# Out projection and FFN of layers 0, 2 and 3 in one block per pair, final state stored by chunk

**Trace summary.** How to read it: one execution, slowest core, us unless ns; L and a number is a source line. 1 busy time by engine, 2 the same in 40 slices (tenths; PEclk the granted TensorE clock), 3 DMA queues, 4 the chain that set the end, 5 groups by cost and what they waited for, 6 DMA issues and landing times. The chain is left out here.

```text
span 5582.1 us, 40667 instructions
## 1 busy us (share of the span) xinstructions
PE 4992.1 (89%) x14608; PEld 2387.3 (43%) x14608; DVE 3249.5 (58%) x3537; ACT 2119.0 (38%) x2860; POOL 2237.7 (40%) x1181
## 2 busy tenths in 40 slices
PE   8998779989868899958889998999999989899897
PEld 4443224467636444423334443444444434465343
DVE  1663358845457322249998998999899412114222
ACT  1563520045333211136665665666566211112111
POOL 1004220000022000039998998999999402002020
PEclk9898889999989999979999999999999999999898
DMA  2001030000010121141126447445544200000101
GB/s 72 1 1 38 29 130 34 12 31 1 8 33 1 38 72 68 49 114 37 40 59 168 131 134 173 131 134 143 159 134 132 99 30 0 23 1 8 38 0 60
DMA packets 172631, 358.22 MB, mean 64 GB/s; under 512 B 18510, under 2 KB 52430, under 8 KB 168334
## 3 DMA queue, kind: packets, MB, share of 16 engines
q1 hardware_dynamic: 164366, 327.82, 19.5%
q0 software_dynamic: 8064, 27.80, 1.4%
HBM read 299.98 MB, written 55.57 MB: 64 GB/s over the span
## 5 line engine op out<-in xcount | busy, mean ns | idle before, releaser
L2663 POOL TENSOR_TENSOR l2scan_h<-l2scan_dtx,l2scan_Bb 128x1024 f32<-128x1024 f32 x512 | 1199.6, 2362 | 72.2 <-DMA l2scan_Bb<-l_ssm 52.5
L2567 PE MATMUL l2scan_yp<-l2scan_h,ident 128*128 128x512 f32 x2048 | 984.0, 615 | 136.1 <-POOL l2scan_h L2688 123.6
L2632 ACT ACTIVATE l2scan_ring<-l2scan_dt,l2scan_A 128x512 f32<-128x512 f32 x1024 | 661.2, 681 | 507.6 <-DVE l2scan_h L2744 401.2
L2567 PEld LDWEIGHTS l2scan_yp<-l2scan_h,ident 128*128 128x128 f32 x2048 | 393.0, 195 | 663.5 <-issue 485.4
L2557 PE MATMUL l2scan_low_z<-state,l2scan_Wz 128*128 128x512 f32 x1024 | 485.4, 607 | 3.5 <-DMA l2scan_Wz<-l_attn_in_z 3.5
L2688 POOL TENSOR_TENSOR l2scan_h<-l2scan_h,l2scan_Cb 128x1024 f32<-128x1024 f32 x192 | 452.7, 2358 | 13.4 <-DVE l2scan_h L2733 5.8
L2228 PE MATMUL l2in_acc<-state,l2in_W 128*128 128x512 f32 x1024 | 444.3, 594 | 11.8 <-DMA l2in_W<-l_attn_in_x 11.8
L2744 DVE TENSOR_TENSOR l2scan_h<-l2scan_ring,l2scan_Cb 128x1024 f32<-128x1024 f32 (+1 forms) x384 | 394.4, 1041 | 46.3 <-DMA l2scan_Cb<-l_ssm 41.2
L2733 DVE TENSOR_TENSOR_SCAN l2scan_ring<-l2scan_ring,l2scan_carry,l2scan_h 128x512 f32<-128x512 f32 x320 | 392.7, 1273 | 0.0
L2733 DVE TENSOR_TENSOR_SCAN l2scan_ring<-l2scan_ring,l2scan_h 128x512 f32<-128x512 f32 x320 | 373.3, 1212 | 10.2 <-POOL l2scan_h L2663 10.2
L2354 PE MATMUL l2scan_oacc<-l2scan_oy,l2scan_oW 128*128 128x512 f32 x768 | 353.2, 592 | 1.1 <-DMA l2scan_oy<-l_y 1.1
(11 more groups left out here) (463 smaller groups left out, 7638.4 us busy)
## 6 DMA issues: line engine op xcount, KB each, us to landing
l2scan_oy<-l_y SPq DMA_DIRECT2D x192, 512.0 KB
l2scan_Wz<-l_attn_in_z SPq DMA_DIRECT2D x64, 512.0 KB, 3.6
l2scan_oW<-l_attn_out_w SPq DMA_DIRECT2D x192, 128.0 KB
l_xc<-l2in_xc SPq DMA_DIRECT2D x16, 1024.0 KB
l2scan_xc<-l_xc SPq DMA_DIRECT2D x64, 256.0 KB, 5.1
l2scan_Bb<-l_ssm SPq DMA_DIRECT2D x32, 512.0 KB, 8.3
l2scan_Cb<-l_ssm SPq DMA_DIRECT2D x32, 512.0 KB, 25.1
l_y<-l2scan_zs SPq DMA_DIRECT2D x64, 256.0 KB, 4.8
```

The lines of the kernel that those rows point to most:

```text
L2567: last = t.matmul(yp[:, :], K.ident[:, :], h[:, st % SLOTS, j, :], start=g == 0 and j == 0, stop=g == NSG - 1 and j == SGR - 1)
L2632: a.activation(bank(st, j), dt[:, q % 2, :], ACT.Exp, scale=A[:, ct, n:n + 1]).then_inc(dA_ok, 1)
L2663: g_.tensor_tensor(h[:, st % SLOTS], dtx[:, None, :].to_broadcast([P, SGR, NT]), Bb[:, g * SGR:(g + 1) * SGR, :], ALU.mult).then_inc(dBx_o ...
```

**Starting point.**

- median of three runs: 5585.18 us (5584.5 to 5586.26)
- the profiled execution: 5583.94 us, span 5582.1 us
- TensorE matmul busy: 4992.1 us, 89% of the span
- VectorE, ScalarE, GpSimd busy: 3249.5, 2119.0, 2237.7 us
- granted TensorE clock, mean: 0.944
- between out projection and FFN of layer 3, 5194 to 5231 us: TensorE busy 18.11 of 37 us, granted clock 0.59
- moved by DMA: 358.22 MB

**Task.**

```python
def _layernorm(x, axis=-1, eps=1e-05):
    m = jnp.mean(x, axis=axis, keepdims=True)
    v = jnp.var(x, axis=axis, keepdims=True)
    return (x - m) / jnp.sqrt(v + eps)
...
# L0: out projection; FFN of 16 heads on permuted features
    return out @ Wo_w.T + Wo_b
    ...
    t = t[:, perm].reshape(b * l, h, d)
    t = jax.nn.gelu(jnp.einsum('bhd,hdm->bhm', t, up), approximate=False)
    t = jnp.einsum('bhm,hmd->bhd', t, down).reshape(b * l, h * d)[:, unperm]
...
# L2: out projection of 2048 channels; dense FFN with int4 weights
    return jnp.einsum('bdl,hd->blh', y, out_proj_w)
    ...
    y = x[:, perm] @ w.T
    return y + bias
...
# L3: out projection of 256 channels; dense FFN plus routed LoRA
    return jnp.einsum('bqd,dc->bqc', out, Wo) + bo
    ...
    probs = softmax(x @ router_W.T + router_b)
    w = top-8 probabilities of 15, added up by expert_map over 8 experts
    h = jnp.einsum('btd,erd->bter', x, A)
    return x @ base_W.T + base_b + jnp.einsum('bter,eor->bto', h * w[..., None], B) * 2.0
...
    x = _layernorm(x + attn(x)); x = _layernorm(x + ffn(x))    # for each of the four layers
```

**Patch.** Out projection and FFN of layers 0, 2 and 3 share a block, one norm object that counts 8 chunks, and six PSUM banks; each engine runs the code of the first and then of the second. Norm steps of the first stage's last chunk come at places in the second's first chunk. In layer 2 all norms, in layer 3 those of the FFN, are folded: GpSimd adds the two remaining tiles, and TensorE sums one. Layer 2's out projection has two weight buffers for three. Layer 3's router for chunk 0 runs within the out projection. The store block goes; each chunk is stored when scaled, the last in four parts.

```diff
+class Pair:
+    def __init__(self, s, K, nz, folded):
+        self.ln = LayerNorm(s, K, nz, 2 * CHUNKS, CHUNKS, folded)
+        self.bank = s.ps("bank", [P, 6, NT])
+    def run(self, nc, a, b):
+        a.then, b.ahead = b, a
+        with nc.Block() as block:
...
+            @block.gpsimd
+            def _(g):
+                a.gpsimd(g)
+                b.gpsimd(g)
+                a.gpsimd_work(g)
+                b.gpsimd_work(g)
+
+            @block.tensor
+            def _(t):
+                a.tensor(t)
+                b.tensor(t)
...
 class LayerNorm:
     def chunk(self, i):
-        return self.z[:, i % self.nz] if self.nz else cols(self.K.X, i)
+        return self.z[:, i % self.nz] if self.nz and i >= self.in_place else cols(self.K.X, i % CHUNKS)
...
     def v_scale(self, v, i, link, out):
         v.wait_ge(self.rstdok, i + 1)
-        r = self.stats[:, 1:2, :].to_broadcast([P, KT, NT])
-        v.tensor_tensor(out, self.chunk(i), r, ALU.mult).then_inc(self.done, 1)
+        n = self.scales if i == self.total - 1 else 1
+        r = self.stats[:, 1:2, :].to_broadcast([P, KT // n, NT])
+        for q in range(n):
+            ks = slice(q * KT // n, (q + 1) * KT // n)
+            v.tensor_tensor(out[:, ks], self.chunk(i)[:, ks], r, ALU.mult).then_inc(self.done, 1)
...
     def g_sums(self, g, i, z_ok, before):
...
+        g.tensor_tensor(a, a, b, ALU.add).then_inc(self.halved, 1)
+        g.wait_ge(self.halved, self.halves(i) + 3)
+        g.tensor_tensor(a[:, 0], a[:, 0], a[:, 1], ALU.add).then_inc(self.summed, 1)
...
     def t_mean(self, t, i):
...
+        n = 1 if self.folds[i] else 2
+        for j in range(n):
+            last = t.matmul(self.stats[:, 0, :], self.K.mean_w[:, :], self.part[:, j], start=j == 0, stop=j == n - 1)
+        last.then_inc(self.mean, 1)
...
 class DenseLN:
     def tensor(self, t):
...
-                if i == CHUNKS - 1:
+                if self.final() and i == CHUNKS - 1:
                     for k in self.TILE_SUMS_AT.get(m, ()):
                         self.ln.t_mean_tile(t, k, self.acc_free, i * KT)
...
 class L0Ffn(DenseLN):
+            else:
+                t.wait_ge(self.ahead.acc_free, CHUNKS * KT - 2 + 2 * q)
...
 class L2Out(DenseLN):
-        self.W = s.sb("W", [P, 3, CT, P])
+        self.W = s.sb("W", [P, self.RING, CT, P])      # RING = 2
...
 class L3Out(ThinLN):
+    def t_after(self, t, i, m):
+        if i == 2 and m == 4:
+            self.then.r.t_score(t, 0)
+        if i == 2 and m == 6:
+            self.then.r.t_logits(t, 0)
+        if i == 3 and m == 1:
+            self.then.r.t_turn(t, 0)
...
 class L3Ffn(DenseLN):
+        to = self.out.rearrange("(k p) (c t) -> c p k t", p=P, c=CHUNKS)
+        for i in range(CHUNKS - 1):
+            e.wait_ge(self.ln.done, self.first + i + 1)
+            e.dma_start(to[i], cols(self.K.X, i)).then_inc(self.K.out_stored, 16)
+        for q in range(self.STORES):
+            ks = slice(q * KT // self.STORES, (q + 1) * KT // self.STORES)
+            e.wait_ge(self.ln.done, self.first + CHUNKS - 1 + q + 1)
+            e.dma_start(to[CHUNKS - 1][:, ks], cols(self.K.X, CHUNKS - 1)[:, ks]).then_inc(self.K.out_stored, 16)
...
     def t_start(self, t):
-        self.r.t_first(t)
         t.wait_ge(self.ab_in, 32)
         t.wait_ge(self.spread_ok, 1)
+        t.wait_ge(self.ahead.acc_free, CHUNKS * KT)
```

More of the change, by code:

```diff
@@ L92, with __init__ @@
     PARTS, LAST_PARTS = 2, 4
-    def __init__(self, s, K, nz=2):
-        self.s, self.K, self.nz = s, K, nz
+    def __init__(self, s, K, nz=2, chunks=CHUNKS, in_place=0, folded=()):
+        self.s, self.K, self.nz, self.total, self.in_place = s, K, nz, chunks, in_place
+        self.folds = [i in folded for i in range(chunks)]
+        self.scales = 1
         self.z = s.sb("z", [P, nz, KT, NT]) if nz else None
@@ L111, in chunk, with halves @@
     def chunk(self, i):
-        return self.z[:, i % self.nz] if self.nz else cols(self.K.X, i)
+        return self.z[:, i % self.nz] if self.nz and i >= self.in_place else cols(self.K.X, i % CHUNKS)
+    def halves(self, i):
+        return sum(6 if f else 4 for f in self.folds[:i])
     def parts(self, i):
-        n = self.LAST_PARTS if i == CHUNKS - 1 else self.PARTS
+        n = self.LAST_PARTS if i == self.total - 1 else self.PARTS
         w = KT // n
@@ L166, in t_var @@
             t.wait_ge(self.done, i)
-        t.matmul(self.stats[:, 1, :], self.K.mean_w[:, :], self.sq[:, 0], start=True, stop=False)
-        t.matmul(self.stats[:, 1, :], self.K.mean_w[:, :], self.sq[:, 1], start=False, stop=True).then_inc(self.var, 1)
+        n = 1 if self.folds[i] else 2
+        for j in range(n):
+            last = t.matmul(self.stats[:, 1, :], self.K.mean_w[:, :], self.sq[:, j], start=j == 0, stop=j == n - 1)
+        last.then_inc(self.var, 1)
     def t_mean_tile(self, t, m, z_ok, before):
-        i = CHUNKS - 1
+        i = self.total - 1
         if m == 0:
@@ L236, with _ @@
 ACC = 4
+class Pair:
[5 more added lines that the diff above has]
+        with nc.Block() as block:
+            @block.sync
+            def _(e):
+                a.sync(e)
+                b.sync(e)
+            @block.gpsimd
[8 more added lines that the diff above has]
+                b.tensor(t)
+            @block.vector
+            def _(v):
+                a.vector(v)
+                b.vector(v)
+            @block.scalar
+            def _(c):
+                a.scalar(c)
+                b.scalar(c)
 class DenseLN:
@@ L251, with __init__ @@
     TILE_SUMS_AT = {5: (0, 1, 2), 6: (3, 4), 7: (5, 6)}
-    def __init__(self, s, K, acc=ACC):
-        self.s, self.K, self.ln, self.ACC = s, K, LayerNorm(s, K, self.NZ), acc
-        self.acc = s.ps("acc", [P, acc, NT])
+    FOLDED = ()
+    def __init__(self, s, K, acc=ACC, pair=None, first=0, banks=None):
+        self.s, self.K, self.pair, self.first = s, K, pair, first
+        self.ahead = self.then = None
+        self.ln = pair.ln if pair else LayerNorm(s, K, self.NZ, folded=self.FOLDED)
+        self.acc = pair.bank[:, banks] if pair else s.ps("acc", [P, acc, NT])
+        self.ACC = banks.stop - banks.start if pair else acc
         self.acc_ready = s.sem("acc_ready")
@@ L258, in __init__, with final @@
         self.v_order = s.sem("v_order")
+    def final(self): return self.then is None
     def t_before(self, t, i): pass
@@ L268, in a_start, with t_mean_due, t_var_due, v_centre_due @@
     def a_start(self, a): pass
-    def due(self, n, at):
-        i, m = divmod(n - at, KT)
-        return i - 1 if m == 0 and 1 <= i < CHUNKS else None
+    def t_mean_due(self, n):
+        i, m = divmod(n - self.MEAN_AT, KT)
+        return self.first + i - 1 if m == 0 and i < CHUNKS and self.first + i else None
+    def t_var_due(self, n):
+        i, m = divmod(n - self.VAR_AT, KT)
+        return self.first + i - 1 if m == 0 and i < CHUNKS and self.first + i else None
+    def v_centre_due(self, n):
+        i, m = divmod(n - self.CENTRE_AT, KT)
+        return self.first + i - 1 if m == 0 and i < CHUNKS and self.first + i else None
+    def v_scale_due(self, n):
+        i, m = divmod(n - self.SCALE_AT, KT)
+        return self.first + i - 1 if m == 0 and i < CHUNKS and self.first + i else None
+    def t_late(self, t, n):
+        if self.ahead and n == 0 and self.ahead.VAR_AT == KT:
+            self.ln.t_var(t, self.first - 2)
+    def v_late(self, v, n):
+        if self.ahead and n == 1 and self.ahead.VAR_AT == KT:
+            self.ln.v_scale(v, self.first - 2, self.link, cols(self.K.X, CHUNKS - 2))
+    def a_late(self, a):
+        if self.ahead and self.ahead.VAR_AT == KT:
+            self.ln.a_std(a, self.first - 2)
     def t_stats(self, t, n):
-        i = self.due(n, self.MEAN_AT)
-        if i is not None:
+        self.t_late(t, n)
+        i = self.t_mean_due(n)
+        if i is not None and i >= 0:
             self.ln.t_mean(t, i)
-        i = self.due(n, self.VAR_AT)
-        if i is not None:
+        i = self.t_var_due(n)
+        if i is not None and i >= 0:
             self.ln.t_var(t, i)
@@ L296, in tensor @@
                 self.t_after(t, i, m)
[L297 to L300, removed]
+        if self.final():
+            for n in range(CHUNKS * KT, (CHUNKS + 1) * KT):
+                self.t_stats(t, n)
+            self.ln.t_mean_tile(t, KT - 1, self.acc_free, (CHUNKS - 1) * KT)
+            self.ln.t_var_last(t)
     def v_stats(self, v, n):
-        i = self.due(n, self.CENTRE_AT)
-        if i is not None:
+        i = self.v_centre_due(n)
+        if i is not None and i >= 0:
             self.ln.v_centre(v, i)
-        i = self.due(n, self.SCALE_AT)
-        if i is not None:
-            self.ln.v_scale(v, i, self.link, cols(self.K.X, i))
+        self.v_late(v, n)
+        i = self.v_scale_due(n)
+        if i is not None and i >= 0:
+            self.ln.v_scale(v, i, self.link, cols(self.K.X, i % CHUNKS))
     def vector(self, v):
@@ L317, in vector @@
```

(139 more changed lines are left out.)

103 lines of the change are left out of this document (45 added, 58 removed).

**Effect.** Change in run time: -2.7%.

| | before | after |
|---|---|---|
| median | 5584.84 us (4 runs) | 5435.98 us (4 runs, 5428.29 to 5438.12) |
| ratio, 95% interval | | 0.9731 (0.9714 to 0.9748) |
| span of the profiled execution | 5582.1 us | 5434.9 us |
| TensorE matmul busy | 4992.1 us, 89% | 4925.0 us, 91% |
| GpSimd busy | 2237.7 us | 2304.8 us |

The kernel is 148.9 us faster. The timeline of VectorE after the change, at the three boundaries that the earlier trace rows shows before it. Columns: start, us, engine, line, operation, out and in, count, idle before. Where several evictions are merged in a row, the last one starts at start + us less one duration, so at 550.50 and 5100.77.

A forecast was written before the change was run, and what follows sets the result against it. TensorE was taken as the limit inside stages, nearly idle between them while norm, barrier and weights ran in series. Savings of 42 (layer 2), 43 (layer 3), 30 (layer 0) and 18 (end) sum to 133: 5585 becomes 5452 us, range 5430 to 5482.

The forecast's parts named there:

- the pace of 0.43 us for a matmul instruction: Timeline reading: 42 matmul instructions lie behind an eviction that waited 17.34 us, so 0.43 us each.
- The boundary was to shrink to the 16 matmul instructions of one tile: Layer 2, last out eviction to first FFN eviction: 36.0 us shrink to 6.9, saving 29.
- Tile sums that leave the out projection: Layer 2: ten tile-sum matmuls leave the out stage, saving 4.3 us.
- Folding: Layer 2: folding halves the statistics of six norms, saving 10.3 us.
- The moved norm: Layer 2: the moved norm of chunk 3 adds 1.7 us.
- the router of chunk 0 moves into the out stage and costs about 9 there: Layer 3: over 20 router matmuls, with waits between three engines, cost about 9 us in the out stage.
- The dropped tile sums and their waits: Layer 3: tile sums dropped and their wait give about 5 us.
- The kept part of the boundary: Layer 0: of 46.7 us, up projection, Gelu and down projection keep 9.
- The norm moved among short tiles: Layer 0: the moved norm costs about 8 us in matmuls, GpSimd waits and ScalarE work.
- The gather of rows: Layer 0: earlier weight loads slow the gather of rows by some 2 us.
- The store: Kernel end: with 2 MB left, in four parts behind four scales, it ends at about 5564 us, saving 18.
- The way to a slower kernel: Rival: in-order engines stall TensorE 6 us in each of 24 chunks, giving 5596 us; slower by over 0.2%: chance 0.02.

**Why the prediction was right.**

The forecast was 5452 us, with 5430 to 5482 as its range; measured were 5435.98 us, and 5443.2 in a second session. Direction and main mechanism held: time between stages was cut to what the next tile needs. The gain was 149 us where 133 was forecast, and most of that miss is one layer, layer 3. In layer 0 the total came near by errors that cancel, and that part is luck.

**Main cause.** Before the change the norm of an out projection's last chunk, a barrier and the next weights ran in series with TensorE nearly idle. From the last out eviction to the first FFN eviction 47.4, 36.0 and 63.3 us passed in layers 0, 2 and 3; after it 6.5, 6.9 and 16.8, together 116.6 us less. The largest single part is the norm: with each pair left as it is and only that norm kept in series, the kernel took 5504.3 us, and the stages it touches were 59 to 64 us longer. FFN weights asked for only after the out projection cost 19 us there and gave 3.6 back ahead of it, the router in series 13 us, folding undone 15.5 us, the old store 17 us. These parts make 120 to 125 of 149 us. What is left was not measured by itself; the barriers, and weights that come early where nothing else fills the gap, are the candidates. The Trainium skill, "DMA: Bandwidth & Descriptors", section "Rules for kernel authors", says to issue a DMA early, compute, and wait for its semaphore late; the trace agrees, with layer 2's 12.9 us of waiting for weights before the change and none after it.

The gaps also cost clock. Layer 3's boundary before and after (length, busy us and count of PE, PEld, DVE, ACT, POOL, granted clock, DMA share, GB/s):

```profile
5183.30:5246.60 63.30, 37.93 (x91) 16.00 (x90) 19.66 (x32) 12.01 (x14) 1.31 (x3) 0.73 0.23 84
```

```profile
5100.80:5117.60 16.80, 15.73 (x37) 7.10 (x38) 1.42 (x4) 1.91 (x3) 11.98 (x6) 1.00 0.00 0
```

What remains of the boundary runs at full clock, which is why the pace of 0.43 us for a matmul instruction, read inside a stage, priced it well.

**Layer 2: 42 us forecast, 40.2 measured.** The boundary was to shrink to the 16 matmul instructions of one tile: 29 us forecast, 29.1 measured. Tile sums that leave the out projection gave 4.3 us as forecast; the same 4.3 came back with the serial norm. Folding was put at 10.3 us and gave 8.9: 5.1 in the out stage, and 3.8 in the FFN, where a chunk went from 58.4 to 57.1 us, 1.3 less where 1.7 was counted. The moved norm was put at 1.7 and cost 2.1; as much left the FFN when the norm was put back in series. This was the cleanest place: long tiles, nothing else in the way.

**Layer 3: 43 us forecast, 54.8 measured.** The boundary of 63.3 us less 15.5 kept was to give 48, and gave 46.5. That folding pays for the moved norm was right: the FFN took 291.2 us both times, and 296.3 with folding undone. The step that failed is the term "the router of chunk 0 moves into the out stage and costs about 9 there". It costs nothing: with the router taken out of that stage again, the stage took 72.0 us against 71.6. Two things were wrong in it. The router's 28 matmul instructions take 3.6 us, 0.13 each, and were priced like full ones at 0.43. And the stage has holes: without the router TensorE stood there 7.1 us for GpSimd's sums of squares, with it 2.9, and without it the clock fell after the second wait, so that four matmuls took 3.55 us in place of 1.98. The router fills that hole and no more. The dropped tile sums and their waits were put at 5, and the stage got 8.3 us shorter; 6.0 came back with the norm in series, set against a trace of the changed kernel with a like clock. The rest is not settled; over the last 35 us of the stage the granted clock was 0.90 before and 1.00 after. The terms as written also add up to 44, not 43. So of the 12 us missed 9 are the router, 3.3 the shorter stage, 1 the sum, less 1.5 at the boundary.

**Layer 0: 30 us forecast, 32.0 measured, by errors that cancel.** The terms as written (46.7 less 9, 8 and 2) give 28 us; 30 was taken. The kept part of the boundary was put at 9 us and was 6.5. The shorter out stage (10.0 us) was left out, although layer 3's was counted; 7.4 of it came back with the serial norm. The norm moved among short tiles was put at 8 us and cost 15.4: an FFN tile there takes 3.8 us, and in the first chunk TensorE had some 8 us of added matmuls and stood for some 6, 4.2 of them for one mean, because GpSimd had the norms of chunks 2 and 3 to do one after the other. The gather of rows was put at 2 and lost 3.6; with the weights asked for late this loss is gone, which shows its cause. The Trainium skill, "PSUM — Partial Sum Buffer", section "Engine vs sequencer instructions", says that queues of ScalarE, VectorE and GpSimd are strictly first in, first out and that matmuls start in program order; the trace agrees: the next tile's matmuls stood behind the mean that waited 4.18 us.

**The store: 18 us forecast, 18.2 in the traces, 16.9 with the store alone put back.** Earlier stores during the last FFN cost it nothing (291.2 us either way).

**The way to a slower kernel** that the prediction named, a stall of 6 us in each of the 24 chunks of the three pairs, was far off. In the worst chunk, the first of layer 0's FFN, 13.8 us were added, 6 of them stalls; in layers 2 and 3 the whole FFN was not slower.

**What to carry to other kernels.**

Price a boundary from the last eviction of one stage to the first of the next, and take off only what the next tile needs; do it for every pair alike, the shorter stage ahead of it included. Before work that moves into another stage is counted as added TensorE time, look at TensorE's waits there and at what such matmuls take in the trace: small ones can be far cheaper than a full one, and they can fill a hole. Beyond the holes they cost what they take. Where the receiving tiles are short, count instead the busiest helper engine in the chunk that gets two norms at once.

**What was not expected of the hardware.**

The changed kernel's executions spread more (5428 to 5455 us over eight) than the first four of the kernel before (5583 to 5586); in a later session that one too went from 5575 to 5596. In the two traces of the same changed program, one stretch of layer 3's out projection had a granted clock of 1.00 in one and 0.92 to 0.95 in the other, and took 71.6 and 76.8 us. TensorE stood in the same places in both. At the same wait of 2.9 us for GpSimd's sums the clock stayed at 1.00 in the first trace (5055 to 5065 us) and fell to 0.72 in the second (5075 to 5080 us), and the four matmuls behind it took 1.98 and 3.53 us. What the engine did before was the same attention stage in both, and what decided between them was not found. A difference of 5 us in a stage that an edit does not reach can therefore not be put down to the edit.
